# Opening and last feed-forward stages of a fused attention and adapter kernel, reordered

**Profiler page.** The page is one execution under the profiler, slowest core; times in us unless marked ns, Lnnn a source line. Parts: engine busy times, 40 slices in busy tenths (PEclk is TensorE's granted clock), DMA queues, the critical chain, the costliest instruction groups (busy, mean ns, idle before and its releaser), DMA issues.

```text
span 1460.5 us, 24178 instructions
## 1 busy us (share of the span) xinstructions
PE 1391.1 (95%) x8122; PEld 1201.3 (82%) x8130; DVE 1149.7 (79%) x2776; ACT 943.8 (65%) x2344; POOL 639.3 (44%) x725
## 2 busy tenths in 40 slices
PE   5899999999999999999999999999899997999986
PEld 4688888888888888888888888888787655888875
DVE  7888887888888788888878878889799676777742
ACT  5777787878777777877777878787666523322220
POOL 5545554645464436544653545464432122232210
PEclk9999999999999999999999999999999999999997
DMA  4311211111121112011211121111013251111000
GB/s 147 133 37 30 73 59 30 60 50 64 32 73 30 58 30 73 30 66 37 73 59 30 32 70 59 37 59 37 15 30 113 112 185 47 44 52 66 21 10 15
DMA packets 25501, 83.09 MB, mean 57 GB/s; under 512 B 7185, under 2 KB 8081, under 8 KB 21153
## 3 DMA queue, kind: packets, MB, share of 16 engines
q0 software_dynamic: 13600, 42.48, 9.1%
q1 hardware_dynamic: 11152, 38.90, 7.6%
q10 hardware_dynamic: 624, 0.15, 0.0%
HBM read 79.41 MB, written 2.10 MB: 56 GB/s over the span
## 4 chain that ended last, share of the span: by engine, by line
PE 75%; DVE 13%; ACT 5%; issue 4%; POOL 1%; DMA 1%; SPq 0%; DVEq 0%; POOLq 0%; ACTq 0%
PE M L1559 16%; PE O L1614 13%; PE S L1579 13%; PE M L1814 10%; PE T L1601 8%; PE S L1559 7%; PE T L1902 2%; DVE pT L1072 2%; PE T L1891 1%; DVE prob L1082 1%; PE T L1559 1%; ACT pT L697 1%; PE S L1566 1%; PE T L1620 1%; PE T L1566 1%
## 5 line engine op out<-in xcount | busy, mean ns | idle before, releaser
L544 POOL DMA_INDIRECT kv_raw<-in_kv,rows x256 | 267.4, 1044 | 126.0 <-issue 63.7
L1082 DVE CUSTOM_DVE_ANT_0 prob<-S,mask,rms 128x640 f32<-128x640 f32 x256 | 225.6, 881 | 107.6 <-PE S L1579 104.9
L1579 PE MATMUL S<-kT,qT 128*128 128x320 f32 x1536 | 274.0, 314 | 2.0 <-DVE qT L1405 1.8
L1579 PEld LDWEIGHTS S<-kT,qT 128*128 128x128 f32 x1536 | 242.1, 189 | 20.5 <-DVE qT L1405 2.9
L1614 PE MATMUL O<-pT,vc 128*128 128x512 f32 x768 | 242.9, 424 | 7.4 <-DVE pT L1072 7.0
L611 POOL TENSOR_TENSOR vc<-kv_raw,vc 128x512 fp32r<-128x512 f32 x64 | 83.0, 1298 | 379.5 <-ACT vc L869 379.5
L697 ACT ACTIVATE pT<-T 128x512 fp32r<-128x512 f32 x320 | 187.2, 585 | 94.4 <-PE T L1601 94.3
L1072 DVE TENSOR_TENSOR pT<-T,pT 128x512 fp32r<-128x512 f32 x320 | 219.5, 686 | 25.1 <-ACT pT L697 24.1
L722 ACT ACTIVATE prob<-prob,nbias 128x640 f32<-128x640 f32 x256 | 211.6, 826 | 26.3 <-DVE nbias L1082 19.3
L1814 PE MATMUL M<-wq,xT 128*128 128x512 f32 x768 | 204.2, 413 | 17.7 <-DVE wq L1013 12.7
L1601 PE MATMUL T<-ident,prob 128*128 128x128 f32 x1280 | 192.8, 274 | 2.2 <-DVE prob L1096 2.2
(11 more groups left out here) (291 smaller groups left out, 2347.2 us busy)
## 6 DMA issues: line engine op xcount, KB each, us to landing
wq_raw<-in_wq SPq DMA_DIRECT2D x8, 1024.0 KB, 4.9
wo_raw<-in_wo SPq DMA_DIRECT2D x8, 1024.0 KB, 4.9
wkv_raw<-in_wkv SPq DMA_DIRECT2D x8, 512.0 KB, 3.4
kv_raw<-in_kv,rows POOLq DMA_INDIRECT x256, 3.0
w_raw<-in_w SPq DMA_DIRECT2D x2, 1024.0 KB, 7.0
res<-in_x SPq DMA_DIRECT2D x8, 256.0 KB, 3.3
we_raw<-in_we SPq DMA_DIRECT2D x2, 1024.0 KB, 6.1
out_x<-osb SPq DMA_DIRECT2D x8, 256.0 KB, 2.8
```

The source lines that it names most:

```text
L544: pool.indirect_dma_start(kv_raw[:, n.par, t, :], None, io["kv"], bass.IndirectOffsetOnAxis(ap=rows[:, n.c, t:t + 1], axis=0))\
L1082: dve.tensor_tensor_reduce(prob[:, n.par, h, :].rearrange("p (a k) -> p a k", a=2), S[:, h % 2, :, 0:HALF], mask[:, n.c, :].rearrange("p ( ...
L1579: ins = pe.matmul(S[:, h % 2, half, 0:HALF], qT[:, a, h * P:(h + 1) * P], kT[:, b, half * HALF:(half + 1) * HALF], start=(a == 0 and b == ...
```

**Old kernel.**

| | before |
|---|---|
| time, median of 3 runs | 1465.62 us (1465.33 to 1466.25) |
| the profiled execution's span | 1460.5 us |
| TensorE (PE) busy | 1391.1 us, 95% |
| VectorE (DVE) busy | 1149.7 us, 79% |
| ScalarE (ACT) busy | 943.8 us, 65% |
| GpSimd (POOL) busy | 639.3 us, 44% |
| chain that ended last, TensorE's share | 75% |

**Task.**

```python
# L0 attention: 32 query heads in 8 groups of 4, one KV head a group; paged cache
q, k, v = x @ Wq.T, x @ Wk.T, x @ Wv.T            # per head, 128 wide
q, k = rope(rmsnorm(q, wq), pos), rope(rmsnorm(k, wk), pos)
kc, vc = k_cache[block_table], v_cache[block_table]  # 512 cached keys
p = softmax(where(valid, q @ [kc, k].T * SCALE, -1e30))
x = x + concat_heads(p @ [vc, v]) @ Wo.T
# L0 feed-forward: quantised product; L1: weight picked per batch,
# then 64 small experts, top 16 of them
x = x + (dequant(mx(x)) @ dequant(mx(W)).T + bias)
x = x + x @ W1[ids].T
x = x + (gate(top16(x)) * (x @ A.T)) @ B.T
# L2: W plus a low-rank part per batch, then base + 16 experts, top 2
# L3: low-rank adapter per batch, then a base plus Fourier coefficients
```

**Change tried.** In the opening, only x of batch 1 is split on ScalarE ahead of step -1 (before: 1 to 7); x of batches 2 and 3 to 7 follow in step -1. On VectorE the low part of x of batch 1 and the key rotation table move into step -1, one batch's x and three masks go ahead of the key scaling of step -1, five masks behind it, x of 3 to 5 to the end of step 0. The raw x of batch 1 gets a buffer of its own. The gathers for step 1 move behind the reciprocal root of step -1 on GpSimd. Two scalings of the rotation angle become one instruction.

In the feed-forward part, the expert weights `we` are split earlier and `l3b` later; `b_wx` does its main product ahead of the wait for `h_lo`; the mixed expert input is copied and split in two halves with a semaphore step each; and the last three rounds of the loop get lists written out, in which the last two batches' mix goes to the banks `turned` and `lin`.

```diff
@@ ScalarE, ahead of step -1
-            for b in range(1, NB):
-                x_hi(b)
+            x_hi(1)
@@ ScalarE, step
                         act.activation(junk[:, h, :], qs[:, h * P:(h + 1) * P], ACT.Square, accum_out=ssq[:, d, h:h + 1])
+                    if n.k < 0:
+                        x_hi(2)
...
                     act.activation(kT[:, 0, 0:CACHED], T[:, 1, :], ACT.Copy).then_inc(z.kc_hi, 1)
+                if n.k < 0:
+                    for b in range(3, NB):
+                        x_hi(b)
@@ GpSimd
             gather(Step(None, 0))
-            gather(Step(None, 1))
             run(pool, step)
@@ GpSimd, step, behind rms
+                if n.k < 0:
+                    gather(Step(None, 1))
@@ VectorE, ahead of step -1
             rope_table(qA, qB, qw)
-            dve.wait_ge(z.x_hi, 2)
-            split_x(1)
             dve.wait_ge(z.wkv_hi, 2)
             dve.tensor_tensor(wkv[:, 1, :, :], ...)
-            rope_table(kA, kB, kw)
@@ VectorE, step
                     dve.tensor_tensor(q1[:, :, HD:P], ...).then_inc(z.q_roped, 1)
+                if n.k < 0:
+                    dve.wait_ge(z.x_hi, 2)
+                    split_x(1)
+                    rope_table(kA, kB, kw)
...
+                if n.k < 0:
+                    late_x((2,))
+                    masks(range(0, 3))
                 if cur:
                     rcp(n, 2)
...
-                if n.it is None and n.k <= 0:
-                    opening(n)
+                if n.k < 0:
+                    masks(range(3, NB))
+                if n.k == 0:
+                    late_x((3, 4, 5))
@@ TensorE, step
-                    if n.it is None and n.k + 1 <= 3:
-                        pe.wait_ge(z.x_lo, n.k + 2 if n.k + 1 < 3 else NB)
+                    if n.k + 1 < NB:
+                        pe.wait_ge(z.x_lo, n.k + 2)
@@ ScalarE, feed-forward
             w1_hi(1)
+            we_hi(0)
             a_quantised(1)
             wb_hi()
+            we_hi(1)
@@ TensorE, feed-forward
-                pe.wait_ge(f.h_lo, b + 1)
                 product(up_t[:, 0:NX], ... wx ..., KC, last=False)
+                pe.wait_ge(f.h_lo, b + 1)
                 product(up_t[:, 0:NX], ... lbx ..., 1, first=False)
...
                 pe.wait_ge(f.mix_done, b + 1)
-                pe.wait_ge(f.out_sb, b)
-                turn(mix0, msb[:, 0:HID], KC, None)
-                turn(mix1, msb[:, HID:2 * HID], KC, f.mix_t)
+                if b == NB - 2:
+                    pe.wait_ge(f.y_lo, NB)
+                    pe.wait_ge(f.e1_bias, NB)
+                elif 0 < b < NB - 2:
+                    pe.wait_ge(f.out_sb, b)
+                for half in range(2):
+                    turn(mix_bank(b, half), msb[:, half * HID:(half + 1) * HID], KC, f.mix_t)
...
-            for s in range(1, NB + 3):
+            for s in range(1, NB):
...
+            b_gated(NB - 1)
+            d_l3b(NB - 3)
+            c_wc(NB - 2)
+            c_mix(NB - 2)
+            d_ag(NB - 3)
+            b_wb(NB - 1)
+            c_we_first(NB - 2)
+            b_x2(NB - 1)
+            c_we_second(NB - 2)
+            b_la(NB - 1)
+            b_wx(NB - 1)
+            d_x3(NB - 2)
+            c_wc(NB - 1)
+            d_l3b(NB - 2)
+            c_mix(NB - 1)
+            d_ag(NB - 2)
+            c_we_first(NB - 1)
+            c_we_second(NB - 1)
+            d_x3(NB - 1)
+            d_l3b(NB - 1)
+            d_ag(NB - 1)
```

More of the change, by code:

```diff
@@ L242, in __init__, with high_part, low_part @@
         self.bias_sb = semaphore("t_bias_sb")
-WEIGHTS = ("wc0", "wr", "wa", "wc1", "wc2", "wc3", "wx", "la", "lb", "wb", "we0", "we1", "ag", "l3b")
-def part(name):
-    return WEIGHTS.index(name) + 1
+HIGH_ORDER = ("wc0", "wr", "wa", "wc1", "wc2", "wc3", "wx", "la", "lb", "we0", "wb", "we1", "ag", "l3b")
+LOW_ORDER = ("wc0", "wr", "wa", "wc1", "wc2", "wc3", "wx", "la", "lb", "wb", "we0", "we1", "ag", "l3b")
+def high_part(name):
+    return HIGH_ORDER.index(name) + 1
+def low_part(name):
+    return LOW_ORDER.index(name) + 1
 KB = 1024
@@ L309, in program @@
         oT = at("oT", 185.75, [P, 2, REP * P], F32R)
+        x_second = at("x_second", 185.75, [P, KC, P])
         wo = at("wo", 189.75, [P, 2, REP, HID], F32R)
@@ L418, in program @@
         key_no = prob[:, 1, 1, 0:KEYS // 2].bitcast(FP16)
-        x_raw = [q1[:, :, :], q2[:, :, :]] + [prob[:, 1, r, 0:HID].rearrange("p (k n) -> p k n", k=KC) for r in (2, 3)]             + [wo_raw[:, r, :].rearrange("p (k n) -> p k n", k=KC) for r in range(REP)]
+        x_raw = [q1[:, :, :], x_second[:, :, :]] + [prob[:, 1, r, 0:HID].rearrange("p (k n) -> p k n", k=KC) for r in (2, 3)]             + [wo_raw[:, r, :].rearrange("p (k n) -> p k n", k=KC) for r in range(REP)]
         ysb, zsb = stage[:, 0, :], stage[:, 1, :]
@@ L424, in program @@
         slot = lambda b: b % INFLIGHT
+        mix_bank = lambda b, half: ([turned, lin] if b >= NB - 2 else [mix0, mix1])[half]
         block = ctx.enter_context(nc.Block())
@@ L838, in c_mix @@
             def c_mix(b):
-                act.wait_ge(f.mix_t, b + 1)
                 act.wait_ge(f.d_done, b)
-                act.activation(pt[:, 0, 0:KC, :], in_chunks(mix0), ACT.Copy)
-                act.activation(pt[:, 0, KC:EK, :], in_chunks(mix1), ACT.Copy).then_inc(f.mix_hi, 1)
+                for half in range(2):
+                    act.wait_ge(f.mix_t, 2 * b + half + 1)
+                    act.activation(pt[:, 0, half * KC:(half + 1) * KC, :], in_chunks(mix_bank(b, half)), ACT.Copy).then_inc(f.mix_hi, 1)
             def d_x3(b):
@@ L972, in _ @@
                     w1_hi(a + 1)
-                if s == 1:
-                    we_hi(0)
                 if a < NB:
@@ L978, in _ @@
                     b_x2(b)
-                if s == 1:
-                    we_hi(1)
                 if a < NB:
@@ L992, in _ @@
                     c_exp(b)
+            d_lora(NB - 3)
+            b_gated(NB - 1)
+            c_mix(NB - 2)
+            b_x2(NB - 1)
+            b_lora(NB - 1)
+            d_x3(NB - 2)
+            c_exp(NB - 1)
+            d_lora(NB - 2)
+            c_mix(NB - 1)
+            d_x3(NB - 1)
+            d_lora(NB - 1)
         @block.vector
@@ L1022, in rope_table, with late_x, masks @@
                 link(dve.scalar_tensor_tensor(out=B[:, :, HD:P], in0=sin, scalar=-1.0, in1=w2, op0=ALU.mult, op1=ALU.mult))
-            def opening(n):
-                for b in ((), (2, 3, 4, 5), (6, 7))[n.k + 1]:
+            def late_x(batches):
+                for b in batches:
                     dve.wait_ge(z.x_hi, b + 1)
                     split_x(b)
[L1029 to L1032, removed]
+            def masks(batches):
+                for c in batches:
+                    last = dve.tensor_scalar(mask[:, c, :], key_no, len_f[:, c:c + 1], MASKED, ALU.is_ge, ALU.mult)
+                link(last)
             dve.wait_ge(z.pos_in, 16 * 3)
@@ L1040, in _ @@
             ROUND = 12582912.0
-            link(dve.tensor_scalar(turn, ang, float(1 / (2 * np.pi)), None, ALU.mult))
-            link(dve.tensor_scalar(turn, turn, ROUND, None, ALU.add))
+            link(dve.tensor_scalar(turn, ang, float(1 / (2 * np.pi)), ROUND, ALU.mult, ALU.add))
             link(dve.tensor_scalar(turn, turn, ROUND, None, ALU.subtract))
@@ L1198, in wc_lo @@
             def wc_lo(k):
-                dve.wait_ge(f.high, part(f"wc{k}"))
+                dve.wait_ge(f.high, high_part(f"wc{k}"))
                 lo(wc[:, 1, k, :], [up, mix0][k % 2], wc[:, 0, k, :], f.low)
             def wr_lo():
-                dve.wait_ge(f.high, part("wr"))
+                dve.wait_ge(f.high, high_part("wr"))
                 lo(wr[:, 1, :, :], lin[:, 0:KC * NE1].rearrange("p (k n) -> p k n", k=KC), wr[:, 0, :, :], f.low)
             def wa_lo():
-                dve.wait_ge(f.high, part("wa"))
+                dve.wait_ge(f.high, high_part("wa"))
                 lo(wa[:, 1, :, :], wa_raw[:, :, :], wa[:, 0, :, :], f.low)
             def wx_lo():
-                dve.wait_ge(f.high, part("wx"))
+                dve.wait_ge(f.high, high_part("wx"))
                 lo(wx[:, 1, :, :], in_chunks(dbank)[:, :, 0:NX], wx[:, 0, :, :], f.low)
             def la_lo():
-                dve.wait_ge(f.high, part("la"))
+                dve.wait_ge(f.high, high_part("la"))
                 lo(la[:, 1, :, :], in_chunks(mix1), la[:, 0, :, :], f.low)
             def lb_lo():
-                dve.wait_ge(f.high, part("lb"))
+                dve.wait_ge(f.high, high_part("lb"))
                 dve.scalar_tensor_tensor(out=lbc[:, 1, :], in0=up, scalar=2.0, in1=lbc[:, 0, :].bitcast(F32),
@@ L1231, in wb_lo @@
             def wb_lo():
-                dve.wait_ge(f.high, part("wb"))
+                dve.wait_ge(f.high, high_part("wb"))
                 lo(wb[:, 1, :, :], wb_raw[:, :, :], wb[:, 0, :, :], f.low)
             def we_lo(half):
-                dve.wait_ge(f.high, part(f"we{half}"))
```

(82 more changed lines are left out.)

**Estimate beforehand.** TensorE was taken to bound the kernel almost everywhere, starving only in the opening, first feed-forward round and end. Terms 4 + 2.5 + 10.5 = 17 us gave 1448.6 us, range 1442 to 1456.

**Outcome.** The kernel now needs 1.3% less time.

The changed kernel takes 1447.29 us, the median of 3 runs (1446.22 to 1447.99), against 1465.62 us before (1465.33 to 1466.25). The ratio is 0.9873 with a 95% interval of 0.9851 to 0.9896: faster by 18.3 us.

A forecast was written before the change was run, and what follows sets the result against it.

The forecast's parts named there:

- The end, forecast 10.5 us: Last feed-forward rounds: output wait goes, wx and last mix come earlier, last 24 we matmuls start sooner; about 10.5 us.
- The wx product of batch 7: End: output wait goes, second we product covers the split of x2, wx no longer waits; wx ends 4.5 us earlier.
- The last mix: End: its spread was to finish at about 1431 us instead of 1435.85.
- the 24 we matmuls: End: start near 1433 instead of 1441.77, some 2 us after the spread, and take 6 instead of 8.56 us.
- stays as it was: End: the chain behind the last 24 we matmuls was to be unchanged.
- The credited order of wx: End, batch 7: wx no longer waits, one of the reasons given for wx ending 4.5 us earlier.
- The opening, forecast 4 us: Opening: earlier k/v projection and shorter later waits, partly given back on VectorE; 4 us off in all.
- The first half of the step: Opening: k/v projection starts near 19 instead of 22.64, 3.6 us, with part given back by VectorE.
- a debt that I had named without a price: Opening: VectorE gives part of the 3.6 us back, as masks and one x precede step 0's work; unsized.
- The second half: Opening: 5.05 us wait for x and VectorE's delay by six masks (1.86 us) mostly go; GpSimd holds step 1's key.
- The first feed-forward round, forecast 2.5 us: wx runs inside the 4.26 us wait for hb: 3 us, less up to 1 us for ScalarE's earlier we split.
- The rival, a clock that stays low over a dozen products: Low clock lengthens a dozen 12-matmul products by 1.6 us each, opening stays GpSimd-bound: 1469 us; chance of slower 0.02.

**Why the prediction was right, and where it was not.**

The main cause of the 18.3 us is the end of the feed-forward part. With the three written-out rounds turned back into the loop, and the last two batches' mixed input back in the banks that the output product also uses, the kernel took 1454.3 us against 1447.3: 7.0 us. With the new lists kept and only the old banks (and the order that they force) put back it took 1453.2 us, so 5.9 of these 7.0 us come with the banks of their own, `turned` and `lin`, which stage a has left by then (in the traces 5.6 us, of which 3.2 are waits and 2.4 are clock, by the table below). They take the output add of one batch out from between the mix of the next and its transposes. The halved mix adds to it: with the mix waited for in one piece the kernel took 1449.8 us. The first feed-forward round and the opening give the rest: with the old opening put back it took 1449.4 us.

How the end's 10.0 us are made up can be read from the time between the start of batch 6's la product and the start of the last output add, by taking off what each product ran over its full-clock time (we 2.99 for 12 matmuls and 5.73 for 24, wc 2.97, l3b 1.55, the 8 transposes 1.07):

| kernel | end, us | over full clock, us | rest, us |
|---|---|---|---|
| before | 58.71 | 4.4 | 54.3 |
| loop's end, old banks, halved mix | 55.66 | 2.9 | 52.8 |
| new lists, old banks | 54.35 | 3.7 | 50.7 |
| changed kernel | 48.74 | 1.3 | 47.5 |
| changed, mix in one piece | 49.33 | 0.35 | 49.0 |

In each of these kernels the slowed products stand on the chain that ends last, so that they may be taken off. The steps are 1.5 us for the halves, 2.1 for the order, 3.2 for the banks, 6.8 in all; the other 3.1 of the 10.0 us are clock. The halves come out alike in both pairs (54.3 to 52.8, and 49.0 to 47.5).

Point by point:

- Where the kernel is bound: the prediction said that TensorE bounds it nearly everywhere and starves only in the opening, the first feed-forward round and the end. That held. Between the q projection of step 3 and the end of the attention, and again from batch 1 to batch 6, the two traces move by 0.8 and 1.1 us only, both in the wrong direction; the 1.1 lies right behind the first round, where three products took 1.6 us more at a lower clock.
- The end, forecast 10.5 us: it gave 10.0. The wx product of batch 7 was to end 4.5 us earlier and ended 4.8 earlier, counted from batch 6's la product. The last mix was to be spread some 4.8 us earlier and came 4.7 earlier; the 24 we matmuls were to start 2 us behind it and started 2.2 behind, and were to take 6 us and took 5.73. These terms add up to 11.3 us (from an end at 1450.33 to one at 1439), and not to the 10.5 that the sum has; measured, the 24 matmuls ended 11.25 us earlier. One thing here was missed: the chain behind them "stays as it was", but its l3b product ran at half clock, 2.83 us instead of 1.55, and this cost 1.3 us. So the 10.5 came near the 10.0 by two errors that cancel. The credited order of wx gave 1.0 us here: with wx put back behind its wait, the last mix was spread 1.0 us later.
- The opening, forecast 4 us, for which no sum was given: mis-sized, it measured 2.1 to 2.3 us (2.1 with the old opening put back, 2.3 between the two traces). The first half of the step was right, the k/v projection moved from 22.64 to 19.03. But the first scores moved by 1.1 us only. VectorE is one reason: from 18 to 30 us it was busy for 11.82 of 12.00 us, with the key table, x of two batches and eight masks in front of these scores, a debt that I had named without a price, and TensorE waited for it for 0.88 and 0.56 us instead of 0.56. The other is a wait that I had put at nothing: the rows that GpSimd gathers for step 0 landed at about 22.9 us, and TensorE, now early, waited 2.19 us for them. The q projection behind them then took 2.91 us instead of 2.08, at a lower clock. These are readings of the trace; no run moved the masks or the gathers alone, so the shares stay open. The second half, that both later waits mostly go, was too hopeful by half: the 5.05 us for x became 2.60 us for the low part of the cached keys, which VectorE wrote behind the key of step 1, and that waited for GpSimd's root until 38.04 us (about 39 was forecast). Of the 3.1 us that the scores of step 1 had gained, 1.5 were left at the next k/v projection (48.22 against 49.76 us), since these first scores ran 1.97 us instead of 1.15 at a lower clock (0.69 of full from 38 to 45 us).
- The first feed-forward round, forecast 2.5 us: mis-sized the other way, it measured 4.6, from the transposes of batch 1's quantised x to that batch's la product. With wx behind its wait again the round took 3.4 us more, of which some 2.2 are products at the lower clock, and the whole kernel 3.3 us more (1450.6 us). With the old places of we and l3b the round took 3.6 us more in the one execution traced, and the kernel 1.2 us more by the medians, in runs that differ by 6.2 us. So each closes a part, and what each is worth by itself is not settled. TensorE's waits in the round fell from 9.45 to 5.01 us. What was left out is the 2.09 us that the x1 product had waited for `xa`, held up on VectorE by l3b; it is gone. The up to 1 us that ScalarE's earlier copies were to cost didn't show.
- The rival, a clock that stays low over a dozen products: it did not come. The changed kernel's granted clock was 0.986 over the whole span against 0.985 before, in the profiled executions.

The two mis-sized terms, 4 against 2.3 and 2.5 against 4.6, have opposite signs, and the 1.9 us given back in between was not in the sum. The total was forecast at 17 and measured at 18.3 us, with 15.0 between the two traces. That the total is so near is partly luck, as the terms are not that good.

A half-clock stretch falls partly by chance, so its share should be taken with care. The kernel with we and l3b in their old places has the same lists and waits as the changed one from 1396 us on, and its windows show:

```profile
1396.00:1403.00 7.00, 6.68 (x46) 5.85 (x45) 3.07 (x10) 0.65 (x2) 0.24 (x1) 1.00 0.00 0
1403.00:1411.00 8.00, 7.54 (x27) 6.35 (x28) 4.45 (x16) 0.97 (x4) 1.03 (x1) 0.58 0.00 0
```

where the changed kernel kept full clock for the same work:

```profile
1394.00:1434.00 40.00, 37.72 (x216) 31.67 (x215) 19.30 (x56) 6.50 (x16) 3.86 (x3) 1.00 0.04 14
1434.00:1446.00 12.00, 5.17 (x20) 3.90 (x19) 2.42 (x4) 0.96 (x2) 1.26 (x1) 0.61 0.06 22
```

So the 3.1 us of clock in the end are not shown to be an effect of the change; the 6.8 us of waits are. That they are all chance isn't shown either: the granted clock was 0.986, 0.986 and 0.988 in three executions of the changed kernel, and 0.981 to 0.986 with a median of 0.983 in 14 of the kernel before. By my estimate 0.003 of 1450 us is some 4 us, so clock can be that much of the 18.3 us.

**What to carry to other kernels.**

At the drained end of a software pipeline, look for banks that an earlier stage no longer needs: giving the last rounds buffers of their own removed waits that a new order of the same work left standing. Put an independent product ahead of a wait, not behind it (1.0 us here at the end, where the lists were else the same), and split a copy in two where the reader can start on the first half. When work moves out of one engine's way at the start, count what it then stands in front of on the next engine, and what else has to have landed by then: of 3.6 us won on ScalarE, 1.1 were left at the first scores, behind VectorE's longer list and the landing of the gathered rows.

**What the runs showed of the hardware.**

TensorE fell to the lower of its two clock levels (1.2 of 2.4 GHz) in places that differ between kernels with the same work and waits. In the kernel with we and l3b in their old places the granted clock was 0.58 from 1403 to 1411 us, after TensorE had been busy for 6.68 of the 7.00 us before, with waits of 0.34 and 0.45 us just ahead of the fall; the changed kernel had the same two waits at the same place and kept full clock. The l3b and wc products there took 2.71 and 5.06 us, against 1.55 and 2.99 in the changed kernel. The Trainium skill, page "TensorE: Matmul & The Clock Gate", Part 1, says that the throttled state is the default and that activity releases it; this stretch fell behind activity, so by that rule the trace does not agree, and why the clock fell there stays open.
